# A two-layer kernel (recurrent layer, then cross-attention): VectorE's order around the group norm and the order of the attention's beginning changed together

### What does this kernel compute?

```python
# layer 0, for each head: outs[t] = r_t . (u * k_t v_t + s);  s = w_t * s + k_t v_t
a4 = att.reshape(b, l, H, S)                    # group norm over the 8 channels of a head
att = (a4 - mean(a4)) * rsqrt(var(a4) + EPS) * gn_w + gn_b
x = x + att * g @ Wo.T
xn2 = ln(x); x = x + sigmoid(xr @ ffn_Wr.T) * (square(relu(xk @ ffn_Wk.T)) @ ffn_Wv.T)
# layer 1
q = x @ Wq + bq; k = ctx @ Wk + bk; v = ctx @ Wv + bv        # 32 query heads, 8 key heads of 8
attn = softmax(q k^T * scale + mask)
out = layernorm((attn v) @ Wo + bo + x) * gamma + beta
```

### Which lines change?

In the recurrent layer the reciprocal of the group norm becomes a function of its own. The entry's statistics are issued ahead of it, and the entry's normalise and the queries' subtraction between it and the rest of the group norm; all three stood behind the group norm.

In the attention's beginning GpSimd sets qtail and the constant rows of kst 0 and 1 (formerly VectorE's), VectorE those of kst 2 and 3 (formerly GpSimd's) and only after the split of the first keys. The first keys' parts are stored as each is ready. The mask's zero rows, the first mask split and the first split of maxima are issued behind the second sequence's keys, and SyncE loads queries and keys of three stacks first, then the mask, then the first negated maxima. The first maxima wait for kst 0 and 1 and no longer for the mask's rows.

```diff
--- before.py
+++ after.py
@@ -723,11 +723,14 @@
             def time_free(h):
                 return chan_b[h][0:L, 0:2 * E]
 
-            def group_norm(g):
+            def invert_deviation(g):
 
                 dve.wait_ge(S["gv_ready"], g + 1)
                 wait(dve, S["spread_done"], g * 2)
                 nc.vector.reciprocal(gr[:, :], gv[:, :]).then_inc(S["gr_ready"], 1)
+
+            def group_norm(g):
+
                 wait(dve, S["wo_done"], g * 2)
                 for c in range(CH):
                     dve.wait_ge(S["spread_done"], g * 2 + c + 1)
@@ -805,19 +808,20 @@
                     dve.wait_ge(S["g_act"], s * 2 + 2)
                     nc.vector.scalar_tensor_tensor(gT[:, :, :], gh[:, :, :], 1.0, gT[:, :, :], ALU.add, ALU.mult)\
                         .then_inc(S["gate_ready"], 1)
-                if s is not None:
-                    group_norm(s)
+                if e is not None:
+                    dve.wait_ge(S["x_in"], e * 16 + 16)
+                    statistics(0, xt, e)
+                if s is not None:
+                    invert_deviation(s)
+                if e is not None:
+                    wait(dve, S["tr1_done"], e * 2)
+                    normalise(0, xh1, xt, e, "xh1_ready")
                 if m is not None:
                     dve.wait_ge(S["qh_ready"], m * 2 + 2)
                     nc.vector.tensor_tensor(qf[:, :, :], qf[:, :, :], qp[:, 0, :, :], ALU.subtract).then_inc(S["qr_ready"], 1)
-                if e is not None:
-                    dve.wait_ge(S["x_in"], e * 16 + 16)
-                    statistics(0, xt, e)
-                if s is not None:
+                if s is not None:
+                    group_norm(s)
                     residual(s)
-                if e is not None:
-                    wait(dve, S["tr1_done"], e * 2)
-                    normalise(0, xh1, xt, e, "xh1_ready")
                 if s is not None:
                     normalise_output(s)
                 if m is not None:
@@ -903,8 +907,8 @@
         STACK = 16 * 8
         K_OUT = 16 * len(K_PART)
 
-        ONES_SET, KST_SET, MASK_SET, PICK_SET = 3, 9, 15, 8
-        KST01_SET, V1_SET = 6, 10
+        QTAIL_SET, ONES_SET, KST01_SET, MASK_SET, PICK_SET = 4, 7, 13, 15, 8
+        V1_SET, KST23_SET = 4, 10
         V_TILES = [list(range(8)), list(range(8, NS))]
 
         KV_STEPS, V_STEPS = (6, 7, 8, 9, 10, 11), (9, 10)
@@ -1044,19 +1048,24 @@
                 for n in range(3):
                     sp.dma_start(mask3[i][:, n, :], mp_dram[b, :, n * SUB:(n + 1) * SUB, :]).then_inc(S["mask3_in"], 16)
 
-            sp.wait_ge(S["dve_set"], KST01_SET)
+            sp.wait_ge(S["pool_set"], QTAIL_SET)
+            load_queries(0, 0, 0)
+            load_queries(0, 0, 1)
+            sp.wait_ge(S["pool_set"], KST01_SET)
+            load_keys(0, 0, 0)
+            load_keys(0, 0, 1)
+            load_queries(1, 1, 0)
+            sp.wait_ge(S["dve_set"], KST23_SET)
+            load_keys(1, 1, 0)
             sp.wait_ge(S["pool_set"], MASK_SET)
-            load_stack(0, 0, 0)
-            load_stack(0, 0, 1)
             sp.dma_start(mp_dram[:, :, L:3 * SUB, :].rearrange("b k l s -> (b k) (l s)"),
                          mask3[0][0:3 * B, 0:2, :].rearrange("p n s -> p (n s)")).then_inc(S["mp_out"], 16)
             sp.wait_ge(S["mparts_ready"], 1)
             store_mask(0)
             load_mask3(0, 0)
-            load_stack(1, 1, 0)
+            load_negmax(0, 0, 0)
             sp.wait_ge(S["mparts_ready"], 2)
             store_mask(1)
-            load_negmax(0, 0, 0)
 
             def body(b, par):
                 if not is_at(b, B - 1):
@@ -1089,22 +1098,18 @@
         @block.gpsimd
         def _(pool):
             load_mask(pool, 0)
+            for i in range(4):
+                nc.gpsimd.memset(qtail[i][:, :, :], 0.0).then_inc(S["pool_set"], 1)
             nc.gpsimd.memset(half_neg[:, :], -0.5).then_inc(S["pool_set"], 1)
             nc.gpsimd.memset(ones[:, :], 1.0).then_inc(S["pool_set"], 1)
             nc.gpsimd.memset(pick_a[:, :, :], 0.0).then_inc(S["pool_set"], 1)
-
             pool.wait_ge(S["pool_set"], ONES_SET)
-            for i in (2, 3):
-                nc.gpsimd.memset(kst[i][:, :, S2:NS * P], 0.0).then_inc(S["pool_set"], 1)
-            pool.wait_ge(S["pool_set"], ONES_SET + 2)
-            for i in (2, 3):
+            for i in (0, 1):
                 for p in range(2):
                     nc.gpsimd.memset(kst[i][p * HALF_P + 32:(p + 1) * HALF_P, :, 0:S2], 1.0).then_inc(S["pool_set"], 1)
-            pool.wait_ge(S["pool_set"], KST_SET)
-            for i in range(4):
-                nc.gpsimd.memset(qtail[i][:, :, :], 0.0).then_inc(S["pool_set"], 1)
-            for i in range(2):
-                nc.gpsimd.memset(mask3[i][:, :, :], 0.0).then_inc(S["pool_set"], 1)
+            pool.wait_ge(S["pool_set"], ONES_SET + 4)
+            for i in (0, 1):
+                nc.gpsimd.memset(kst[i][:, :, S2:NS * P], 0.0).then_inc(S["pool_set"], 1)
 
             def store_keys(b, *which):
 
@@ -1145,19 +1150,25 @@
 
             pool.wait_ge(S["kv_done"], 3)
             load_ctx(pool, 1)
+            pool.wait_ge(S["kparts_high"], 1)
+            store_keys(0, 0)
+            pool.wait_ge(S["kparts_mid"], 1)
+            store_keys(0, 1)
             pool.wait_ge(S["kparts_ready"], 1)
-            store_keys(0, 0, 1, 2)
-            mask_parts(0)
-            pool.wait_ge(S["mparts_ready"], 1)
-            load_mask(pool, 1)
+            store_keys(0, 2)
             keys_stored(0)
             k_parts(1, 1)
             pool.wait_ge(S["kv_done"], 6)
             load_ctx(pool, 2)
+            for i in range(2):
+                nc.gpsimd.memset(mask3[i][:, :, :], 0.0).then_inc(S["pool_set"], 1)
+            mask_parts(0)
+            pool.wait_ge(S["mparts_ready"], 1)
+            load_mask(pool, 1)
+            max_parts(0)
             mask_parts(1)
             pool.wait_ge(S["mparts_ready"], 2)
             load_mask(pool, 2)
-            max_parts(0)
 
             def body(b, par):
                 max_parts(2 * b + 1)
@@ -1333,7 +1344,7 @@
                     keys_values(1, chunk, c, ps_b[:, chunk, :])
 
             def first_maxima(masked):
-                pe.wait_ge(S["pool_set"], MASK_SET)
+                pe.wait_ge(S["pool_set"], KST01_SET)
                 pe.wait_ge(S["zero_set"], 1)
                 pe.wait_ge(S["pick_set"], PICK_SET)
                 if masked:
@@ -1517,10 +1528,6 @@
 
         @block.vector
         def _(dve):
-            for i in range(2):
-                for p in range(2):
-                    nc.vector.memset(kst[i][p * HALF_P + 32:(p + 1) * HALF_P, :, 0:S2], 1.0).then_inc(S["dve_set"], 1)
-                nc.vector.memset(kst[i][:, :, S2:NS * P], 0.0).then_inc(S["dve_set"], 1)
             nc.vector.memset(ps_o[:, :], 0.0).then_inc(S["zero_set"], 1)
             for i in range(2):
                 nc.vector.memset(v1[i][:, :, :, :], 0.0).then_inc(S["zero_set"], 1)
@@ -1587,9 +1594,13 @@
                 dve.wait_ge(S["count_done"], 1)
                 nc.vector.tensor_reduce(flag[:, :], ps_m[0:1, 0:SCANS], AX, ALU.min).then_inc(S["flag_ready"], 1)
 
-            mask_flag()
             dve.wait_ge(S["kv_act"], 3)
             parts(dve, nc.vector, kp, kvt[0][0:KV * HEAD, :], kr[:, :], "kparts", 1)
+            mask_flag()
+            for i in (2, 3):
+                for p in range(2):
+                    nc.vector.memset(kst[i][p * HALF_P + 32:(p + 1) * HALF_P, :, 0:S2], 1.0).then_inc(S["dve_set"], 1)
+                nc.vector.memset(kst[i][:, :, S2:NS * P], 0.0).then_inc(S["dve_set"], 1)
             maxima_of_half(0, 0, lambda s: None)
             thirds(0, 0)
             maxima_of_half(1, 1, lambda s: None)
```

More of the change, by code:

```diff
@@ L807, in turn @@
                         .then_inc(S["gate_ready"], 1)
-                if s is not None:
-                    group_norm(s)
-                if m is not None:
-                    dve.wait_ge(S["qh_ready"], m * 2 + 2)
-                    nc.vector.tensor_tensor(qf[:, :, :], qf[:, :, :], qp[:, 0, :, :], ALU.subtract).then_inc(S["qr_ready"], 1)
                 if e is not None:
@@ L816, in turn @@
                 if s is not None:
-                    residual(s)
+                    invert_deviation(s)
                 if e is not None:
@@ L820, in turn @@
                     normalise(0, xh1, xt, e, "xh1_ready")
+                if m is not None:
+                    dve.wait_ge(S["qh_ready"], m * 2 + 2)
+                    nc.vector.tensor_tensor(qf[:, :, :], qf[:, :, :], qp[:, 0, :, :], ALU.subtract).then_inc(S["qr_ready"], 1)
+                if s is not None:
+                    group_norm(s)
+                    residual(s)
                 if s is not None:
```

### What did one profiled run look like?

The page is one execution under the profiler, slowest core; times in us unless marked ns, Lnnn a source line. Parts: engine busy times, 40 slices in busy tenths (PEclk is TensorE's granted clock), DMA queues, the critical chain, the costliest instruction groups (busy, mean ns, idle before and its releaser), DMA issues.

```text
span 2756.4 us, 46029 instructions
## 1 busy us (share of the span) xinstructions
PE 2339.7 (85%) x15361; PEld 797.9 (29%) x15361; DVE 2062.1 (75%) x3458; ACT 1630.6 (59%) x3843; POOL 1035.8 (38%) x1124
## 2 busy tenths in 40 slices
PE   4678777764699999999999999999999999999996
PEld 2344433433122222222222222222222222222221
DVE  2888889973777777777777777777777777777780
ACT  3333333321057777667777777667777777667776
POOL 1322122110724444444544444444554444444421
PEclk9788888876589999999999999999999999999999
DMA  7456555345533333333334333334333333334320
GB/s 212 109 105 119 116 117 103 67 54 71 156 96 109 112 109 105 101 97 119 107 106 113 113 108 105 101 97 120 107 110 110 111 109 105 101 97 120 85 57 6
DMA packets 172819, 287.16 MB, mean 104 GB/s; under 512 B 91156, under 2 KB 117766, under 8 KB 170406
## 3 DMA queue, kind: packets, MB, share of 16 engines
q1 hardware_dynamic: 138400, 160.08, 25.6%
q0 software_dynamic: 28160, 101.36, 11.7%
q10 hardware_dynamic: 6022, 22.78, 2.5%
HBM read 200.03 MB, written 84.07 MB: 103 GB/s over the span
## 4 chain that ended last, share of the span: by engine, by line
PE 56%; ACT 13%; DVE 3%; issue 2%; DMA 0%; POOL 0%; POOLq 0%; SPq 0%; DVEq 0%
PE ps_o L1316 21%; PE ps_b L1302 17%; ACT probs L1501 13%; PE ps_m L1219 7%; PE ps_a L1254 4%; PE ps_a L1247 2%; DVE mx L1538 2%; PE ps_m L1274 1%; PE ps_m L1286 1%; PE ps_m L1230 1%; PE ps_m L1281 1%; PE ps_m L1266 0%; DVE kst L1522 0%; DMA k_blocks<-kp 0%; DVE kp L972 0%
## 5 line engine op out<-in xcount | busy, mean ns | idle before, releaser
L1538 DVE TENSOR_REDUCE mx<-ps_a 128x1 f32<-128x482 f32 (+1 forms) x2496 | 1488.0, 650 | 462.7 <-PE ps_a L1254 458.3
L1501 ACT ACTIVATE probs<-ps_b 128x400 f32<-128x400 f32 (+1 forms) x3072 | 1333.5, 509 | 568.9 <-PE ps_b L1302 568.2
L1302 PE MATMUL ps_b<-qst,kst 51*128 51x400 bf16 x3072 | 797.3, 337 | 157.9 <-ACT probs L1501 152.2
L1316 PE MATMUL ps_o<-probs,v 128*9 128x400 f32 x6144 | 659.2, 502 | 3.2 <-ACT probs L1501 0.6
L1254 PE MATMUL ps_a<-kst,qst 48*128 48x482 bf16 (+1 forms) x2304 | 606.5, 375 | 6.4 <-DMA kst<-k_blocks 5.9
L1302 PEld LDWEIGHTS ps_b<-qst,kst 51*128 51x128 bf16 x3072 | 230.8, 94 | 900.7 <-ACT probs L1501 748.7
L301 POOL TENSOR_TENSOR x<-x,xn 128x400 f32<-128x400 f32 x80 | 92.9, 1189 | 328.7 <-DVE x L708 328.7
L1219 PE MATMUL ps_m<-ctx_t,wkv 128*128 128x482 f32 x360 | 193.5, 619 | 0.0
L982 POOL DMA_DIRECT2D ctx_t<-in_ctx_t x31 | 26.7, 863 | 441.2 <-PE ps_m L1219 441.2
L1254 PEld LDWEIGHTS ps_a<-kst,qst 48*128 48x128 bf16 x2304 | 169.2, 95 | 79.4 <-DVE mx L1538 33.3
L1187 POOL TENSOR_SCALAR ve<-mv 100x1 f32<-100x1 f32 x32 | 7.4, 230 | 426.2 <-DVE mv L1578 426.2
(11 more groups left out here) (166 smaller groups left out, 2256.7 us busy)
## 6 DMA issues: line engine op xcount, KB each, us to landing
ctx_t<-in_ctx_t POOLq DMA_DIRECT2D x32, 1444.0 KB, 7.9
k_blocks<-kp POOLq DMA_DIRECT2D x192, 180.5 KB, 3.5
kst<-k_blocks SPq DMA_DIRECT2D x128, 270.8 KB
mask<-mp_dram SPq DMA_DIRECT2D x96, 287.7 KB
mp_dram<-mp SPq DMA_DIRECT2D x32, 846.1 KB
vb<-v_dram SPq DMA_DIRECT2D x128, 200.0 KB, 4.5
ctx_t<-in_mask ACTq DMA_DIRECT2D x25, 722.0 KB, 6.2
mask<-in_mask POOLq DMA_DIRECT2D x32, 564.1 KB, 8.7
```

The source lines that it names most:

```text
L1302: mm = nc.tensor.matmul(dst[:, 0:QC], kst[i][side, u % 2, keys], qst[i][side, u % 2, :], start=True, stop=not masked, skip_group_check=True)
L1316: mm = nc.tensor.matmul(ps_o[32 * u:32 * u + HEAD + 1, 0:QC], v1[par][:, s, HK * j + u, :], probs[s % 2][:, u, :], start=(s == 0), stop=(s ...
L1501: nc.scalar.activation(probs[s % 2][0:rows, u, :], ps_b[0:rows, (HK * s + k) % RING, 0:QC], ACT.Exp)\
L1538: nc.vector.tensor_reduce(mx[j][:, tile, chunk:chunk + 1], ps_a[:, step % RING, 0:n], AX, ALU.max)\
```

### What were the times without the change?

| what | value |
|---|---|
| median of 3 runs | 2764.49 us (2760.89 to 2771.0) |
| profiled execution | 2758.24 us, span 2756.4 us |
| busy share: PE, DVE, ACT, POOL | 85%, 75%, 59%, 38% |
| chain that ended last, by engine | PE 56%, ACT 13%, DVE 3%, issue 2% |
| DVE busy in 424 to 487 us (one turn of the recurrent layer) | 54.72 of 63 us |
| DVE busy in 680 to 727 us (start of the attention) | 22.06 of 47 us |
| granted clock of PE in 680 to 727 and 727 to 773 us | 0.65 and 0.50 |

### Faster or slower?

The kernel needs nearly the same time, 0.19% less.

| | before | after |
|---|---|---|
| median (lowest to highest), 12 runs each | 2764.22 us (2760.02 to 2771.09) | 2758.28 us (2754.74 to 2762.62) |
| ratio | | 0.9981, 95% interval 0.9973 to 0.9989 |
| span of the profiled execution | 2756.4 us | 2753.0 us |

The change takes 0.19% off, 5.2 us by the ratio (3.0 to 7.5 us by its interval). The two profiled executions differ by 3.4 us.

What follows compares the result with a forecast made beforehand. It took one dependent chain through VectorE to bound the recurrent turns, and memsets, key split, stores, loads and first maxima the attention's beginning. Sum: 2764.5 - 7 - 1 = 2756.5 us; predicted 2757 us, range 2748 to 2767.

Steps and rivals of the forecast that it cites:

- The larger term: Attention's beginning: first negated maxima loaded back near 763 us instead of 770.14, taking 7 us off the whole time.
- the mechanism: Recurrent layer: three moved pieces (1.9, 1.35, 0.98 us) fill VectorE's early gaps; later waits grow by about as much.
- the 1 us: Recurrent layer: 0 to 0.4 us gained in each of eight turns, about 1 us in all.
- The first maxima: Attention's beginning: first maxima begin near 717 us instead of 727.14, 10 us earlier, and take as long as before.
- The first step: Split of first keys: VectorE's first cast stays blocked until GpSimd's memsets end, near 699.5 us instead of 706.9.
- The second step: Stores of the first keys' parts: storing each part when it is ready gives about 3 us more.
- the term that was sized too small: First negated maxima: their store stands behind the mask's store and load; load back near 763 us, 7 us earlier.
- The way to slower: Mask path delays first negated maxima past 770 us, group norm's reciprocal half a microsecond later a turn: about 2775 us; slower 0.08.

### Why was the prediction right, and which of its steps were wrong?

It forecast 2757 us: 7 us less from the attention's beginning and 1 us from the recurrent layer. Measured were 2758.28 us and 5.2 us less by the ratio (3.0 to 7.5). The two profiled executions show only 2.7 us for the first and 0.7 us for the second. The larger term was off by more than the total, and that the total came out this near is in part luck.

**The main cause.** The new order of the attention's beginning starts the first maxima 10.1 us earlier, counted from the attention's first matmul, and 7.4 us of that are lost again because the first negated maxima stand behind the mask in SyncE's queue. They are ready at 749.14 us; SyncE first waits for the mask's store and issues its three loads (749.85 to 752.10), then the store of the maxima (752.21). SyncE can read them back 14.1 us later, and TensorE stands 9.39 us. With this store and its loads issued from ScalarE's queue, nothing else changed, the trip took 2.91 us, TensorE did not stand, and the kernel took 2749.55 us, a ratio of 0.9947 against the kernel before. With the attention's part alone the ratio was 0.9977; with the recurrent layer's part alone it was 0.9998.

**The recurrent layer: the mechanism right, the 1 us not shown.** The prediction said that the moved work fills VectorE's early waits and that the later waits grow by as much, since the second residual follows Wo and the last normalise follows GpSimd's power: 1 us in all. VectorE waited 31.1 us less ahead of the reciprocal and of the spread, and 26.5 us more ahead of residual and normalise; from the first to the last group norm it took 507.69 us for 508.38. One turn of the changed kernel (timeline of VectorE) shows the waits:

```profile
480.49 0.78 DVE L730 RECIPROCAL gr<-gv 128x100 f32<-128x100 f32 x1 [1.52 <-ACT gv L598]
...
492.27 0.69 DVE L751 TENSOR_TENSOR x<-bank,x 100x512 f32<-100x512 f32 x1 [0.96 <-PE bank L361]
...
496.58 1.38 DVE L664 TENSOR_SCALAR xh<-x,mv,rstd 100x256 f32<-100x256 f32 x4 [1.65 <-POOL rstd L293]
```

In the same turn of the kernel before, VectorE waited 3.36, 0.47 and 0.38 us at these three places; from the reciprocal to the last normalise it is 16.09 us in both. With the recurrent layer's part alone the kernel's ratio was 0.9998 (0.9986 to 1.001), and its trace had 509.75 us from the first to the last group norm, so the forecast 1 us can't be told from none.

**The first maxima: right in size by luck (10.1 us where 10 were forecast), wrong in two steps that offset each other.** The first step said that VectorE's first cast of the keys stays blocked until GpSimd's memsets end, which makes its end 7.4 us earlier. It did not stay blocked; timeline of both engines after the change:

```profile
687.19 10.82 POOL L1109 MEMSET kst<- 32x2888 bf16 x4
...
693.13 2.43 DVE L976 CAST kp<-kvt 64x1444 bf16<-64x1444 f32 x1 [5.32 <-ACT kvt L1456]
...
699.87 3.43 POOL L1118 DMA_DIRECT2D k_blocks<-kp  x6
```

The cast got in between the third memset (ended 694.79) and the fourth, which took 3.17 us instead of the 2.50 of the one ahead of it. The split ended at 700.46. What was gained is that VectorE's 12.3 us of memsets no longer stand ahead of the split: counted from the attention's first matmul, the cast began 7.4 us earlier and took 2.43 us instead of 5.46, so it ended 10.5 us earlier. VectorE's memsets in the kernel before, the first and the last of them (timeline of VectorE):

```profile
686.33 2.46 DVE L1522 MEMSET kst<- 32x2888 bf16 x1 [15.84 <-PEq L97]
...
698.45 0.14 DVE L1523 MEMSET kst<- 128x92 uint32 x1
```

The second step said that storing each part when it is ready gives 3 us. It gave 0.9 us at most, for all six stores went out in one row behind GpSimd's memsets and its load of the context: the first at 699.87, 0.59 us ahead of the split's end, where it had been issued 0.31 us behind it. GpSimd's memsets became the new limit.

The Trainium skill, page SBUF — State Buffer, section "SBUF: two separate sides", says that VectorE's two-port instructions and GpSimd's hold the shared port pair for a whole instruction and that the other blocks. The trace agrees: 2.43 us for the cast (another cast of this shape took 0.90 in the kernel before), and 0.67 us more for the memset behind it.

**The negated maxima: the direction right, the term mis-sized.** The prediction saw that their store now stands behind the mask's store and load, and put the rows back near 763 us, 7 us earlier than before. They came back at 766.30, 3.8 us earlier. The store went out at 752.21; with the trip of the kernel before (9.75 us) the rows would have been back at 762, near the forecast, but the trip became 14.09 us. This wait behind the mask is the term that was sized too small. The way to slower that the prediction named, the mask path delaying the rows past 770 us and a later reciprocal in every turn, did not happen: the delay was of that kind, but smaller than the gain in front, and the turns kept their time. The mask's loads run slowly; windows of 3 us after the change (length; busy time of PE, PEld, DVE, ACT, POOL; PEclk, DMA share, GB/s) show it:

```profile
752.00:755.00 3.00, 3.00 (x10) 0.62 (x9) 3.00 (x6) 0.00 (x0) 2.91 (x2) 0.50 0.20 68
755.00:758.00 3.00, 3.00 (x6) 0.50 (x5) 3.00 (x6) 0.00 (x0) 2.79 (x2) 0.50 0.19 76
758.00:761.00 3.00, 1.38 (x6) 0.21 (x5) 2.44 (x5) 0.00 (x0) 2.92 (x1) 0.50 0.19 75
```

While the store waits, the DMA engines are busy to 0.19 and move 75 GB/s; an estimate from that and the loads' 863 KB (three of 287.7 KB) is some 12 us for the loads. With GpSimd's load of the third mask put behind the second half's maxima the trip was still 12.49 us (one execution), so that load is not what holds the store up.

The later halves of the changed kernel show that SyncE's queue is not slow by itself. Each half stores its 9.8 KB from this queue; in every second one the mask's loads go ahead of it (timeline of SyncE's queue):

```profile
836.81 2.24 SPq L1049 DMA_DIRECT2D mask<-mp_dram  x3
846.62 0.32 SPq L1030 DMA_DIRECT2D nm_dram<-nm  x1
852.98 0.24 SPq L1034 DMA_DIRECT2D qst<-nm_dram  x1
...
877.57 0.31 SPq L1030 DMA_DIRECT2D nm_dram<-nm  x1
878.95 0.25 SPq L1034 DMA_DIRECT2D qst<-nm_dram  x1
```

The 32 stores with no mask load in the 32 us before them took 1.37 to 3.58 us, and half of them at most 1.39. The 31 stores issued 5.9 to 7.6 us behind the mask's loads took 5.6 to 7.9 us: from the end of the loads' issue to the rows' return it is 13.0 to 14.4 us, and for the first half's store 0.11 and 14.09, 14.2 us. With the first half's store moved to ScalarE's queue, the second half's, 2.1 us behind the mask's loads on SyncE's queue, took 11.11 us: 13.2 us again. The return goes with the mask's loads more than with the time at which the store is issued.

The Trainium skill, page DMA: Bandwidth & Descriptors, section "Why a DMA increments its semaphore by 16 and not by 1", says that a copy uses as many engines, up to 16, as divide the slowest dimension of both sides. By that rule each mask load (slowest dimension 3 in memory, 102 on the chip) runs on 3 of 16 engines; the trace agrees with a busy share of 0.19. The Trainium skill, page DMA: Bandwidth & Descriptors, section "Queues, rings and completion order", says that each engine takes the descriptors of one ring in their order; with it the store would wait on those three engines, as the 14.09 us against 2.91, and the 13.0 to 14.4 us of the later halves, suggest.

**What stays open.** The medians fall by 5.9 us and the ratio says 5.2, while the span of the two profiled executions falls by 3.4 and the beginning of the attention by 2.7. The difference doesn't lie behind the first score: from there to the end it is 1984.0 to 1984.8 us in all six traces. The profiled execution of the kernel before (2758.24 us) was faster than all 12 behind its median (2760.02 and more). From the attention's first matmul to the first score, two traces with the beginning as before gave 86.52 and 88.44 us, and two with the new order 83.78 and 83.96, so single executions differ by some 2 us in this place, and the runs don't settle the rest. No run moved the store ahead of the mask within SyncE's queue; that this alone would do is argued from the later halves, whose other loads differ too.

### What carries over to other kernels?

When a start-up chain is shortened, follow the new time through every queue that it shares: here 10.1 us gained at the maxima became 2.7 because a 9.8 KB store stood behind 863 KB of mask that this branch never reads. Work moved into an engine's early waits gains nothing where its later waits, on other engines, are ended by the same dependent chain; sum the waits after as well as before. A small transfer on which an engine waits belongs ahead of a bulky one, or on another queue; here both were done at once.

### What did the runs show of the hardware?

- A low DMA share doesn't mean a free path: with the engines 0.19 busy, a 9.8 KB store took 14.09 us from its issue to the issue of the load that waits for it, and 2.91 us where it was issued ahead of the bulk and from another queue.
- On one queue the same small store took 1.37 to 3.58 us with no mask load in the 32 us before it, and 5.6 to 7.9 us when issued 5.9 to 7.6 us behind three loads of 287.7 KB.
- VectorE's cast waited out two GpSimd memsets in the kernel before (5.46 us, to 0.76 us past their end), but got in between two of four in the changed one (2.43 us). The four traces with the new order have 2.39 to 2.60 us, the two with the old one 5.46. Which of the two happens isn't explained by these traces.
